# A graph attention layer: the sorting steps' columns laid over both partition halves, biases as bf16 rows

## The diff under test

The eight columns of a step are laid out as four on partitions 0 to 63 and four on 64 to 127: the loaded high parts, the hits and the table have 128 partitions and half the columns. The histogram keeps its old form. The two halves of a lookup write two PSUM banks. The hits of the next step are computed behind the comparisons, not ahead of them. The biases are split into three bf16 rows whose sum is the f32 bias, by operations of GpSimd ahead of its first scatter, and added by one bf16 product. The projections use two PSUM banks instead of three, so the first result is copied out after the third step's table.

```diff
-        hib = [early(STREAMS * P // 2).bitcast(I16)[0:HI, :] for _ in range(2)]
+        hib = [early(SIDE * P // 2).bitcast(I16) for _ in range(2)]
-        hitT = [part(STREAMS * P)[0:HI, :] for _ in range(2)]
+        hitT = [part(SIDE * P) for _ in range(2)]
-        table_sb = part(STREAMS * LO)[0:HI, :]
+        table_sb = part(SIDE * LO)
-        count_ps = bank[0][0:HI, :]
-        sel_ps = [bank[1], bank[6]]
-        qkv_ps = bank[3:6]
+        hist_ps = bank[0][0:HI, :]
+        count_ps = bank[0][:, 0:SIDE * LO]
+        qkv_ps = [bank[3], bank[4], bank[3]]
...
         # SyncE, load_chunks
-                sp.dma_start(hib[b], chunk_hi[bass.ds(st, 1), :].broadcast_to([HI, STREAMS * P])).then_inc(SRCB[b], 16)
+                for side in range(2):
+                    of = slice(side * SIDE * P, (side + 1) * SIDE * P)
+                    sp.dma_start(hib[b][side * HI:(side + 1) * HI, :], chunk_hi[bass.ds(st, 1), of].broadcast_to([HI, SIDE * P])).then_inc(SRCB[b], 16)
...
         # GpSimd, ahead of the scatters: bias_top, bias3, bias_rest become the three pieces
+            pool.wait_ge(S["weights_loaded"], 16 * 13)
+            pool.tensor_copy(bias_bf, bias3).then_inc(S["bias_cut"], 1)
+            pool.wait_ge(S["bias_cut"], 1)
+            pool.tensor_copy(bias_top, bias_bf).then_inc(S["bias_cut"], 1)
+            pool.wait_ge(S["bias_cut"], 2)
+            pool.tensor_tensor(bias_rest, bias3, bias_top, ALU.subtract).then_inc(S["bias_cut"], 1)
...
+            pool.tensor_tensor(bias_bf, bias_top, bias_rest, ALU.add).then_inc(S["bias_cut"], 1)
...
         # ScalarE
                 for j in range(1, SPI):
                     table(j)
                     fill(j)
+                    if j == 2:
+                        act.wait_ge(S["qkv_out"], it * 32)
+                        keep(0)
+                for w in range(1, 3):
+                    keep(w)
...
         # VectorE: hits stand behind the comparisons of the step
-                dve.wait_ge(SRCB[b], n * 32)
-                dve.tensor_scalar(hitT[b], hib[b], part_f[0:HI, 0:1], None, ALU.is_equal).then_inc(S["hit_ready"], 1)
+                dve.wait_ge(SRCB[b], n * 48)
+                dve.tensor_scalar(hitT[b], hib[b], side_f[:, 0:1], None, ALU.is_equal).then_inc(S["hit_ready"], 1)
...
-                    dve.tensor_tensor(sel, sel_ps[b][:, :], lo_oh[b][:, :, :].rearrange("p s l -> p (s l)"), ALU.mult).then_inc(S["sel_free"], 1)
+                    dve.tensor_tensor(sel.rearrange("p (a n) -> p a n", a=2), wide_ps[b][:, :, 0:SIDE * LO],
+                                      lo_oh[b][:, :, :].rearrange("p (a s) l -> p a (s l)", a=2), ALU.mult).then_inc(S["sel_free"], 1)
...
         # TensorE
             def count(b):
-                for s in range(STREAMS):
-                    last = pe.matmul(count_ps[:, s * LO:(s + 1) * LO], hi_oh[b][:, s, :], lo_oh[b][:, s, :],
-                                     start=False, stop=True, skip_group_check=True)
+                for s in range(SIDE):
+                    for side in range(2):
+                        last = pe.matmul(count_ps[side * HI:(side + 1) * HI, s * LO:(s + 1) * LO], hi_oh[b][:, side * SIDE + s, :],
+                                         lo_oh[b][:, side * SIDE + s, :], start=False, stop=True, skip_group_check=True)
...
-                    for s in range(STREAMS):
-                        last = pe.matmul(sel_ps[b][:, s * LO:(s + 1) * LO], hitT[b][:, s * P:(s + 1) * P],
-                                         table_sb[:, s * LO:(s + 1) * LO], start=True, stop=True)
+                    for s in range(SIDE):
+                        for side in range(2):
+                            rows = slice(side * HI, (side + 1) * HI)
+                            last = pe.matmul(wide_ps[b][:, side, s * LO:(s + 1) * LO], hitT[b][rows, s * P:(s + 1) * P],
+                                             table_sb[rows, s * LO:(s + 1) * LO], start=True, stop=True)
...
-                    pe.wait_ge(S["qkv_sb"], it * 3)
-                    pe.matmul(qkv_ps[w][:, :], ones[:, :], bias3[:, w * C:(w + 1) * C], start=True, stop=False)
+                    pe.wait_ge(S["qkv_sb"], it * 3 + w // 2)
+                    pe.matmul(qkv_ps[w][:, :], ones_bf, bias_bf[:, w * C:(w + 1) * C], start=True, stop=False)
```

More of the change, by code:

```diff
@@ L19 @@
 STREAMS = 8
+SIDE = STREAMS // 2
 REC = 12
@@ L56, in layer_kernel @@
     assert HT == 8 and FOLD == 4 and D % FOLD == 0 and NT > 1
-    assert L < 1 << 15
+    assert L < 1 << 15 and 2 * HI == P
     assert SPI % 2 == 0 and SPI * NT == STEPS and (NBLK * GROUP) % (P * PADN) == 0 and NT % 2 == 0
@@ L94, in layer_kernel @@
         srcb = [early(STREAMS * P // 2).bitcast(I16) for _ in range(2)]
-        hib_at = pos_a[0]
-        hib = [early(STREAMS * P // 2).bitcast(I16)[0:HI, :] for _ in range(2)]
-        hib_rest = region_a[HI:P, hib_at:pos_a[0]]
+        hib = [early(SIDE * P // 2).bitcast(I16) for _ in range(2)]
         qx_row, kv_row = early(2 * C), early(2 * C)
@@ L127, in layer_kernel @@
         start_tab = part(STREAMS * LO)[0:HI, :].rearrange("h (s l) -> h s l", s=STREAMS)
-        bias3 = part(3 * C)[0:1, :]
+        bias3, bias_top, bias_rest = (part(3 * C)[0:3, :] for _ in range(3))
+        bias_bf = part(3 * C // 2).bitcast(BF16)[0:3, :]
+        ones_bf = part(P // 2).bitcast(BF16)[0:3, :]
         bo_all, b2_all, xb_row = part(C), part(C), part(2 * C)
@@ L132, in layer_kernel @@
         zeros_bf = part(STREAMS * LO // 2).bitcast(BF16)
-        tri, triT = part(P), part(P)
+        tri, triT, shifted = part(P), part(P), part(P)
         iota_i = part(P).bitcast(I32)
@@ L161, in layer_kernel @@
         part_f = sb("part_f", [P, 1])
+        side_i = sb("side_i", [P, 1], I32)
+        side_f = sb("side_f", [P, 1])
+        first_f = sb("first_f", [P, 3])
         ident = sb("ident", [P, P])
@@ L165, in layer_kernel @@
         quarter_i = sb("quarter_i", [P, 1], I32)
-        ones = sb("ones", [1, P])
         eps_t = sb("eps_t", [P, 1])
@@ L196, in layer_kernel @@
         l_inv = sb("l_inv", [P, HEADS])
-        bank = [ctx.enter_context(nc.psum_tensor(f"bank{i}", [P, 512], F32)) for i in range(8)]
-        count_ps = bank[0][0:HI, :]
-        sel_ps = [bank[1], bank[6]]
+        singles = [ctx.enter_context(nc.psum_tensor(f"bank{i}", [P, 512], F32)) for i in range(4)]
+        wide_ps = [ctx.enter_context(nc.psum_tensor(f"wide{b}", [P, 2, 512], F32)) for b in range(2)]
+        bank = [singles[0], wide_ps[1][:, 0, :], singles[1], singles[2], singles[3], wide_ps[0][:, 0, :], wide_ps[0][:, 1, :], wide_ps[1][:, 1, :]]
+        hist_ps = bank[0][0:HI, :]
+        count_ps = bank[0][:, 0:SIDE * LO]
         turn_ps = bank[2]
-        qkv_ps = bank[3:6]
+        qkv_ps = [bank[3], bank[4], bank[3]]
         scT_ps, sc_ps = bank[0][:, 0:2 * P], bank[0][:, 2 * P:2 * P + 2 * SH]
@@ L208, in layer_kernel @@
         names = """kv00 kv01 kv02 kv03 kv10 kv11 kv12 kv13 kv20 kv21 kv22 kv23 more_loaded rec_loaded src_loaded edges_loaded weights_loaded consts_a pad_ready
-            table_cleared keys_ready turned turned_sb turned_out onehots_free onehots_ready hist_done prefix_in
+            table_cleared bias_cut keys_ready turned turned_sb turned_out onehots_free onehots_ready hist_done prefix_in
             prefix_out info_ready info_out keys_loaded srcb0 srcb1 srcb_used hit_ready g_done sel_free oh1_ready
@@ L260, in _ @@
             for w, b in enumerate((bq, bk, bv)):
-                sp.dma_start(bias3[:, w * C:(w + 1) * C], b.rearrange("(a n) -> a n", a=1)).then_inc(S["weights_loaded"], 16)
+                sp.dma_start(bias3[:, w * C:(w + 1) * C], b.rearrange("(a n) -> a n", a=1).broadcast_to([3, C])).then_inc(S["weights_loaded"], 16)
             for to, b in ((bo_all, bo), (b2_all, b2)):
@@ L374, in _ @@
             pool.memset(region_a[:, used_early:], 0.0).then_inc(S["consts_c"], 1)
-            pool.wait_ge(S["consts_c"], 3)
-            pool.memset(hib_rest, 0.0).then_inc(S["consts_c"], 1)
-            pool.wait_ge(S["consts_c"], 4)
+            pool.memset(ones_bf, 1.0).then_inc(S["consts_c"], 1)
+            pool.wait_ge(S["consts_a"], 3)
+            for k in range(3):
+                pool.tensor_scalar(first_f[:, k:k + 1], part_i[:, :], float(k), None, ALU.is_equal).then_inc(S["consts_c"], 1)
+            pool.wait_ge(S["consts_c"], 7)
+            pool.wait_ge(S["weights_loaded"], 16 * 13)
[4 more added lines that the diff above has]
+            pool.tensor_tensor(bias_rest, bias3, bias_top, ALU.subtract).then_inc(S["bias_cut"], 1)
+            pool.wait_ge(S["bias_cut"], 3)
+            pool.tensor_copy(bias_bf, bias_rest).then_inc(S["bias_cut"], 1)
+            pool.wait_ge(S["bias_cut"], 4)
+            pool.tensor_copy(bias3, bias_bf).then_inc(S["bias_cut"], 1)
+            pool.wait_ge(S["bias_cut"], 5)
+            pool.tensor_tensor(bias_rest, bias_rest, bias3, ALU.subtract).then_inc(S["bias_cut"], 1)
+            pool.wait_ge(S["bias_cut"], 6)
```

(47 more changed lines are left out.)

## The program it belongs to

```python
# L = 4096 nodes, C = 512, 8 heads of 64, E = 131072 edges, HID = 1024
z = ln(x, ln1_g, ln1_b)
q, k, v = (z @ W + b for W, b in ((Wq, bq), (Wk, bk), (Wv, bv)))
scores = sum_d(q[src] * k[dst]) / 8 + edge_attr          # per edge and head
alpha = softmax of scores over the edges of one src      # segment max, sum
att = segment_sum(alpha * v[dst], src) @ Wo + bo
x1 = x + att
z = ln(x1, ln2_g, ln2_b)
y = x1 + silu(z @ W1 + b1) @ W2 + b2
out = layernorm(x + y)
```

## Where the time went without the edit

| what | value |
|---|---|
| time, median of 3 runs | 4160.97 us (4159.09 to 4179.73) |
| the profiled execution's time | 4178.54 us |
| its span | 4176.8 us |
| TensorE busy | 3065.0 us (73%) |
| VectorE busy | 2782.9 us (67%) |
| GpSimd busy | 2708.6 us (65%) |
| ScalarE busy | 1735.0 us (42%) |
| record scatters (L385) in the chain that ended last | 13% |

### Its profile

How to read it: one execution, slowest core, us unless ns; L and a number is a source line. 1 busy time by engine, 2 the same in 40 slices (tenths; PEclk the granted TensorE clock), 3 DMA queues, 4 the chain that set the end, 5 groups by cost and what they waited for, 6 DMA issues and landing times.

```text
span 4176.8 us, 79167 instructions
## 1 busy us (share of the span) xinstructions
PE 3065.0 (73%) x18717; PEld 2384.7 (57%) x18717; DVE 2782.9 (67%) x6364; ACT 1735.0 (42%) x6426; POOL 2708.6 (65%) x2582
## 2 busy tenths in 40 slices
PE   4476778777786861667877887787787778787877
PEld 3344444444444441666666766776676767676765
DVE  9876777677676661566666766766666666676655
ACT  0011121111112110556565656665565656555554
POOL 0077777777777776767666666666666666667660
PEclk9987766767677675889998999999898989999989
DMA  6123232323223224676777777776767676767660
GB/s 241 41 79 86 71 85 74 85 72 84 76 72 81 71 70 154 223 258 226 247 259 237 237 232 259 240 245 210 249 217 249 207 248 223 246 223 255 201 229 27
DMA packets 278978, 719.39 MB, mean 172 GB/s; under 512 B 88372, under 2 KB 88564, under 8 KB 278695
## 3 DMA queue, kind: packets, MB, share of 16 engines
q0 software_dynamic: 212800, 585.60, 42.8%
q1 hardware_dynamic: 66150, 133.51, 11.0%
HBM read 717.15 MB, written 73.02 MB: 189 GB/s over the span
## 4 chain that ended last, share of the span: by engine, by line
issue 20%; PE 17%; DVE 17%; POOL 17%; DVEq 13%; DMA 8%; ACT 7%; POOLq 1%; ACTq 1%; SPq 0%; PEld 0%; PEldq 0%
POOL records L385 13%; PE bank L1194 7%; DMA records<-region_c,pos_i 6%; PE bank L1212 5%; ACT region_c L638 4%; DVEq L233 3%; DVEq L904 3%; DVE region_c L884 2%; PE bank L1236 2%; POOL region_a L489 2%; DVE region_c L895 2%; DVEq L815 2%; DVE region_c L747 2%; DVE region_c L749 1%; PE bank L1202 1%
## 5 line engine op out<-in xcount | busy, mean ns | idle before, releaser
L489 POOL DMA_INDIRECT region_a<-kv,cols x1160 | 1381.3, 1191 | 468.8 <-issue 310.1
L385 POOL DMA_INDIRECT records<-region_c,pos_i x1024 | 1032.8, 1009 | 534.8 <-issue 517.7
L638 ACT ACTIVATE region_c<-region_a,pr 128x64 f32 x4640 | 1123.9, 336 | 26.2 <-issue 26.2
L1194 PE MATMUL bank<-ident,region_c 128*128 128x128 f32 x4640 | 662.6, 305 | 484.2 <-DVE region_c L884 484.2
L1194 PEld LDWEIGHTS bank<-ident,region_c 128*128 128x128 f32 x4640 | 629.2, 201 | 527.1 <-issue 520.5
L884 DVE TENSOR_TENSOR region_c<-region_a,region_c 128x1024 f32 x580 | 673.6, 1221 | 372.7 <-issue 311.2
L1212 PE MATMUL bank<-ident,region_c 128*128 128x128 f32 x4640 | 617.4, 285 | 7.6 <-ACT region_c L638 6.9
L1212 PEld LDWEIGHTS bank<-ident,region_c 128*128 128x128 f32 x4640 | 558.8, 150 | 16.0 <-ACT region_c L638 13.3
L1144 PE MATMUL bank<-region_c 64*128 64x64 f32 x2048 | 357.2, 344 | 234.8 <-issue 213.0
L1144 PEld LDWEIGHTS bank<-region_c 64*128 64x128 f32 x2048 | 338.3, 255 | 324.6 <-issue 292.5
L1155 PE MATMUL bank<-region_b,region_a 128*128 128x512 f32 x768 | 455.6, 748 | 0.0
(11 more groups left out here) (150 smaller groups left out, 3520.2 us busy)
## 6 DMA issues: line engine op xcount, KB each, us to landing
region_a<-srcT SPq DMA_DIRECT2D x128, 256.0 KB
region_a<-kv,cols POOLq DMA_INDIRECT x1160, 5.9
region_a<-hiT SPq DMA_DIRECT2D x128, 128.0 KB
x_rows<-region_c SPq DMA_DIRECT2D x32, 512.0 KB
records<-region_c,pos_i POOLq DMA_INDIRECT x1024
kv<-region_a SPq DMA_DIRECT2D x32, 512.0 KB
records<-region_c SPq DMA_DIRECT2D x32, 480.0 KB, 14.8
region_a<-in_x_dram SPq DMA_DIRECT2D x32, 256.0 KB, 4.2
```

What stands on the lines that cost most here:

```text
L385: pool.indirect_dma_start(records, bass.IndirectOffsetOnAxis(ap=pos_i[j % 2][:, s:s + 1], axis=0), rec_w[j % 2][:, s, :], None).then_inc(S ...
L489: pool.indirect_dma_start(KV[r][:, s, :], None, kv, bass.IndirectOffsetOnAxis(ap=cols[r][:, s:s + 1], axis=0), bounds_check=L - 1, oob_is_ ...
L638: last = act.activation(vw[:, s, of], v_part[:, s, C + hd * D:C + (hd + 1) * D], ACT.Copy, scale=pr[:, s + 1, hd:hd + 1])
L1194: last = pe.matmul(scT_ps[:, a * P:(a + 1) * P], prod_cols[:, i, a * SH:(a + 1) * SH], ident[:, :], start=i == 0, stop=i == D // FOLD - 1, ...
```

## Forecast, written ahead of the run

The prediction took GpSimd's scatters to bound the first phase, so that TensorE and VectorE savings mostly become waiting; it counted on about 12 us of at most 75 us of slip, and forecast 4149 us, range 4115 to 4169 us.

## Measured

New time over old: 1.0089, so slower.

The changed kernel takes 4205.5 us (median; 4195.05 to 4210.97) against 4164.62 us: the ratio is 1.0089, 95% interval 1.0074 to 1.0105, so it is slower by 0.9% (the two medians alone would give 1.0098). The profiled execution took 4198.59 us, its span is 4196.8 us.

The account below looks back on a forecast made before the run.

Parts of the forecast that it names:

- this work falls in GpSimd's idle time and costs nothing: Before GpSimd's first scatter: the bias splitting there fills idle time and should add nothing.
- That GpSimd bounds the loop: First phase: GpSimd's 1024 scatters at 1.34 us set the pace, about 1370 us, a third of the span.
- The 12 us expected from fewer late starts: First phase: of about 75 us at most that can be won, about 12 us was counted on.
- the slip above the scatters' cadence: Scatter loop: 1.34 us per scatter against a 1.26 us cadence, 1024 times, about 75 us at most to win.
- the scatters' own length: Scatter loop: some 50 us of slip, mean 1009 ns against 960 ns, touched only by taking a little VectorE work away.
- the doubled loads delaying the scatters' landing: Rival for slower by over 0.5%: doubled loads would have to delay the landing of GpSimd's scatters; chance 0.07.
- The faster rival: Scatter loop: all slip comes from late positions and VectorE's disturbance, both go; about 4090 us, 1.7% faster; over 0.5% faster: 0.33.

## Looking back

### Why the prediction was wrong

It forecast no change (4149 us, 4115 to 4169 us); the kernel became slower by 0.6 to 0.9%.

**The main cause** is the split of the biases on GpSimd ahead of its first scatter. The prediction's step was that this work falls in GpSimd's idle time and costs nothing. The time was idle, but GpSimd's work does not run beside VectorE's without touching it. Its first cast, an instruction of 1.45 us, was under way from 67.7 us until VectorE's histogram ended at 170.8 us: 104 us. So all the rest of the split fell on VectorE's chain of small operations behind the histogram, which is on the path to the first scatter, and stretched it from 8.0 to 32.9 us. The first scatter moved from 203.2 to 227.4 us, and since GpSimd's scatters set the pace of the phase, no later stage gave the 24 us back. With the bias part alone undone the first scatter was at 202.6 us and the time 1.0004 times that of the kernel before (0.9981 to 1.0027); with the bias part alone added to the kernel before, the first scatter was at 227.6 us and the time 1.0042 times (1.0017 to 1.0068). With the split begun only behind VectorE's chain, cast and chain took 1.45 us and 8 us again, the first scatter was at 218.4 us and the time 1.0031 times (1.0009 to 1.0053).

What the two engines compete for is less sure than that they do. In the chain most operations on SBUF tensors waited (3.42 us instead of 0.18; seven additions 11.36 instead of 1.97), while a reduction (1.02 and 1.00 us) and a scan (0.28 us in both) did not. The Trainium skill, on the page "SBUF — State Buffer" under "Who interferes with whom", states this rule: VectorE and GpSimd share a port pair as an exclusive lock, taken by VectorE's operations in a two-port mode and by those with two SBUF inputs against a GpSimd instruction that reads SBUF, and not by reductions. The traces agree on the reduction, on the cast held by one-hots with two SBUF inputs, and on three of the seven additions, which took 3.2 to 3.4 us each. They do not on the scan, which has two SBUF inputs and ran at its usual 0.28 us beside a GpSimd operation on SBUF, nor on three additions that took 0.22 us beside the last 0.8 us of one. Whether the held operations with one input ran in a two-port mode no run here shows. By the same section of the Trainium skill the lock is held for one instruction. Here the cast did not get in between about 170 one-hot operations that followed each other every 0.60 us without a gap.

**That GpSimd bounds the loop** was right. TensorE's busy time from 900 to 1300 us fell from 304 to 223 us (its lookups over the phase from 354 to 197 us), and the number of scatters in that stretch stayed (297 and 298 GpSimd instructions).

**The 12 us expected from fewer late starts** came. The prediction put the slip above the scatters' cadence of 1.26 us at 75 us, 50 of it in the scatters' own length and 25 in late starts, and counted on 12 us. GpSimd's idle time between scatters fell from 338.4 to 326.2 us. (0.08 us times 1024 is 82, not 75; the trace before has 50 and 26 us of the two kinds.) Why half of the late starts should go, the prediction gave no row for, so that the size came out so well is luck. But the prediction held the scatters' own length to be nearly untouched by the change, and they became longer by 16.4 us (1049.2 against 1032.8 us), so the stretch from first to last scatter start went from 1370.3 to 1374.4 us. Here the step that failed is that the change touches the scatters only by taking a little VectorE work away: it also moves the hits. One-hots and hits both make scatters that meet them longer, and behind the comparisons the hits are a second place in each step where this happens: 126 scatters overlapped the hits alone, and together they took 19 us more than 0.96 us each. With the f32 bias and the hits put back ahead of the comparisons, scatters took 1018.8 us instead of 1051.4 us, the stretch 1350.1 instead of 1376.7 us, and the kernel 0.9970 times the time before (0.9945 to 0.9995).

So the pieces, by the stretches in the traces, are: the split +24 us, the hits behind the comparisons +17 to +29 us, the rest of the loop's rearrangement about -20 us. In the changed kernel's own two traces the later first scatter and the longer stretch come to 28 us together where 0.89% (37 us) was measured, and to 33 us where 0.63% (26 us) was. Each of these stretches is one execution, and kernels with the same loop differ by up to 12 us in it. Which part of the rest gives the 20 us (the halves, the smaller copies or the split loads) wasn't separated.

**The rivals.** For slower, the prediction named only the doubled loads delaying the scatters' landing. With those loads in place and the split and the hits' new position taken out, the kernel was faster than before, so they are not the cause; what made it slower, the split, was in the forecast at nothing. The faster rival, the slip of 75 us vanishing, was right in its mechanism in part: VectorE does disturb the scatters, and its order of operations makes the stretch longer or shorter by 17 to 29 us.

### What to carry to other kernels

Idle time of GpSimd is free only if VectorE has nothing on the path in that stretch that can lock it out or wait for it: read both engines' rows there before work is put in, and see what the last GpSimd operation of it would fall on. Where GpSimd's scatters set the pace, look which VectorE operations make them longer: here the stretch was shorter with these kept together than spread over the step. An engine that isn't the bound can be made much faster (TensorE here by a quarter) and give nothing.

### What was not expected of the hardware

A GpSimd cast of 3x1536 that takes 1.45 us alone took 104.41 us while VectorE ran two-input operations back to back, and ended 1.3 us after the last of them had (170.83 and 172.15 us). VectorE's own pace did not suffer: its histogram began and ended 0.6 us later than before. So in the gapless run only GpSimd was held. Among the short dependent operations behind it the two engines took turns, and there it was VectorE's 0.2 us operations that waited for GpSimd's of 1.4 to 4.2 us.
